# Cross-attention on one core: the K and V projections as four column tiles of 32 in place of whole 128-column matmuls

## The diff under test

`project_k` and `project_v` put out each 128-column matmul as four matmuls with 32 weight columns each, into PSUM rows 0, 32, 64 and 96 of the same bank. Each of the four streams as many columns as the whole one did.

```diff
+        COLUMN_TILES = [slice(32 * n, 32 * n + 32) for n in range(4)]
...
             def project_k(b, par, c, out=MISC):
 
-                mm(bank(out), wkv[0:DC + 1, 0:D], ctxT[0:DC + 1, par, c * CW:(c + 1) * CW], start=True,
-                   stop=True).then_inc(k_proj, 1)
+                for cols in COLUMN_TILES:
+                    last = mm(ps[cols, out, :], wkv[0:DC + 1, cols], ctxT[0:DC + 1, par, c * CW:(c + 1) * CW],
+                              start=True, stop=True, skip_group_check=True)
+                last.then_inc(k_proj, 1)
 
             def project_v(b, par, c, out=MISC):
 
                 for t in range(CH):
                     k = CH * c + t
-                    last = mm(ps[:, out, bass.ts(t, P)], ctxT[0:DC + 1, par, k * P:(k + 1) * P],
-                              wkv[0:DC + 1, D:2 * D], start=True, stop=True)
+                    for cols in COLUMN_TILES:
+                        last = mm(ps[cols, out, bass.ts(t, P)],
+                                  ctxT[0:DC + 1, par, k * P + cols.start:k * P + cols.stop], wkv[0:DC + 1, D:2 * D],
+                                  start=True, stop=True, skip_group_check=True)
                 last.then_inc(v_proj, 1)
```

## What the kernel has to compute

```python
def xattn(q, kv, Wq, bq, Wk, bk, Wv, bv, Wo, bo, scale):   # q: layernorm(x), 4 x 128 x 128; kv: ctx, 4 x 2048 x 96
    qh = heads(q @ Wq + bq)        # 16 heads of 8
    kh = heads(kv @ Wk + bk)       # the K projection:  4 batches x 2048 keys x 128
    vh = heads(kv @ Wv + bv)       # the V projection
    scores = einsum('bhqd,bhkd->bhqk', qh, kh) * scale
    return einsum('bhqk,bhkd->bhqd', softmax(scores), vh) @ Wo + bo

x = x + xattn(layernorm(x), ctx, ...)
x = x + gru_causal_attention_and_glu(layernorm(x))
x = x + mixture_of_8_experts(layernorm(x))
```

## Baseline

| | |
|---|---|
| time, median of 3 runs | 278.03 us (276.93 to 278.74) |
| the profiled execution: own time, span | 278.9 us, 277.1 us |
| TensorE matmuls (PE) | 255.1 us busy (92%), 3555 |
| TensorE weight loads (PEld) | 193.5 us busy (70%), 3555 |
| ScalarE (ACT) | 174.9 us busy (63%), 248 |
| VectorE (DVE) | 123.5 us busy (45%), 349 |
| chain that ended last | PE 70%, issue 9%, ACT 8%, DVE 8% |
| in it, by line | values L1129 19%, scores L1115 14%, experts L1395 8%, exponentials L539 7%, V chunks L1066 6%, K chunks L1059 5% |
| exponential L539 | 128 of them, mean 1025 ns |
| weight load of V chunks L1066 (128 columns) | mean 200 ns |
| weight load of values L1129 (9 columns) | mean 91 ns |
| copy of a K chunk, L693 | mean 691 ns |

### Its profile

The page is one execution under the profiler, slowest core; times in us unless marked ns, Lnnn a source line. Parts: engine busy times, 40 slices in busy tenths (PEclk is TensorE's granted clock), DMA queues, the critical chain, the costliest instruction groups (busy, mean ns, idle before and its releaser), DMA issues.

```text
span 277.1 us, 8268 instructions
## 1 busy us (share of the span) xinstructions
PE 255.1 (92%) x3555; PEld 193.5 (70%) x3555; DVE 123.5 (45%) x349; ACT 174.9 (63%) x248; POOL 36.4 (13%) x70
## 2 busy tenths in 40 slices
PE   7887999997999899999998899998898899989996
PEld 2445866764678667668776567777798558979996
DVE  5796156101742001684435006556775405673122
ACT  6457467897676987676888798875343462405442
POOL 4511002303000021010011330101101350010000
PEclk9999899999999999999999999999999999999999
DMA  7359995996059700005988500000000000000000
GB/s 214 87 95 208 226 243 156 186 207 176 0 95 208 161 2 2 2 2 104 213 173 358 226 5 2 2 2 2 0 1 2 1 2 2 0 5 16 0 2 19
DMA packets 4941, 23.63 MB, mean 85 GB/s; under 512 B 1347, under 2 KB 2212, under 8 KB 2788
## 3 DMA queue, kind: packets, MB, share of 16 engines
q1 hardware_dynamic: 4500, 22.83, 34.1%
q10 hardware_dynamic: 402, 0.23, 0.3%
HBM read 9.17 MB, written 0.26 MB: 34 GB/s over the span
## 4 chain that ended last, share of the span: by engine, by line
PE 70%; issue 9%; ACT 8%; DVE 8%; DMA 2%; POOL 1%; SPq 1%; POOLq 0%; ACTq 0%; DVEq 0%
PE ps L1129 19%; PE ps L1115 14%; PE ps L1395 8%; ACT probs L539 7%; PE ps L1066 6%; PE ps L1059 5%; PE ps L1301 3%; PE ps L1375 2%; DMA ctxT<-in_ctx 2%; PE ps L1377 2%; PE ps L1376 2%; PE ps L1314 1%; PE ps L1342 1%; PE ps L1191 1%; DVE klo L670 1%
## 5 line engine op out<-in xcount | busy, mean ns | idle before, releaser
L539 ACT ACTIVATE probs<-ps 128x1024 f32<-128x1024 f32 x128 | 123.2, 1025 | 37.4 <-PE ps L1115 37.4
L1129 PE MATMUL ps<-probs,vx 128*9 128x128 f32 x2048 | 68.4, 274 | 2.8 <-ACT probs L539 1.4
L1129 PEld LDWEIGHTS ps<-probs,vx 128*9 128x9 f32 x2048 | 50.2, 91 | 18.8 <-issue 8.9
L1115 PE MATMUL ps<-qx,kx 64*128 64x256 f32 x512 | 53.4, 315 | 6.2 <-ACT probs L539 6.1
L1115 PEld LDWEIGHTS ps<-qx,kx 64*128 64x128 f32 x512 | 36.0, 185 | 24.7 <-ACT probs L539 15.3
L594 ACT ACTIVATE hid<-ps 128x256 f32<-128x256 f32 x64 | 22.7, 385 | 18.9 <-PE ps L1377 18.8
L1395 PE MATMUL ps<-w,hid 128*128 128x128 f32 x256 | 32.1, 277 | 0.1
L1395 PEld LDWEIGHTS ps<-w,hid 128*128 128x128 f32 x256 | 30.3, 192 | 1.5 <-issue 1.4
L1375 PE MATMUL ps<-tThi,w1hi 128*128 128x256 f32 x64 | 19.7, 307 | 1.0 <-ACT hid L594 0.4
L1014 DVE SCALAR_TENSOR_TENSOR y<-ps,gates,y 128x128 f32<-128x128 f32 x32 | 9.8, 347 | 22.6 <-PE ps L1395 22.5
L1066 PE MATMUL ps<-wkv,ctxT 97*128 97x128 f32 x128 | 18.6, 293 | 0.8 <-ACT qs_rep L526 0.8
(11 more groups left out here) (223 smaller groups left out, 267.6 us busy)
## 6 DMA issues: line engine op xcount, KB each, us to landing
kx<-khi SPq DMA_DIRECT2D x32, 256.0 KB, 5.2
kx<-klo SPq DMA_DIRECT2D x16, 256.0 KB, 5.2
w<-in_w SPq DMA_DIRECT2D x2, 2048.0 KB, 10.8
ctxT<-in_ctx SPq DMA_DIRECT2D x3, 768.0 KB, 8.0
kx<-kx SPq DMA_DIRECT2D x1, 1024.0 KB, 10.0
wa<-in_wa SPq DMA_DIRECT2D x1, 960.0 KB, 8.7
ctxT<-in_ctx SPq DMA_DIRECT2D x2, 384.0 KB, 5.5
xb<-in_x SPq DMA_DIRECT2D x1, 256.0 KB, 3.3
```

The source lines that it names most:

```text
L539: nc.scalar.activation(probs[:, m % NBUF_P, :].rearrange("p (a n) -> p a n", a=2), score_buf(m), ACT.Exp).then_inc(probs_ready, 1)
L1115: last = mm(ps[:, 2 * (m % 2) + half, bass.ts(n, PT)], kx[rows, par, g, k:k + P], qx[rows, par, g, 0:PT], start=True, stop=True)
L1129: last = mm(ps[32 * i:32 * i + VW, PO + par, bass.ts(g, T)], vx[:, par, 2 * t + n, GH * g + i, :], probs[:, m % NBUF_P, bass.ts(i // 2 * 4 ...
```

## Expected

TensorE was taken as the limit where chunks stand; 19 x 0.20 = 3.8 us, plus about 0.2 us from batch 0's V chunks, less 0.1 us for VectorE, gave 278.0 - 3.9 = 274.1 us, between 271.5 and 277.5.

## On the chip

Slower: a run takes 1.2% more time than it did.

| | before | after |
|---|---|---|
| time, median (range) | 278.03 us (276.93 to 278.74) | 282.13 us (279.67 to 282.89), 5 runs |
| ratio to before, 95% interval | | 1.012 (1.0075 to 1.0165) |
| span of the profiled execution | 277.1 us | 281.0 us |

The kernel became 1.2% slower. The prediction was 274.1 us. The medians in this document are over all runs; the ratios leave disturbed runs out, and of the kernel with V tiled alone, whose profiled execution is a disturbed one, only the places of the stalls are read, not their sum.

The account below looks back on a forecast made before the run.

Parts of the forecast that it names:

- TensorE's own work: Chunk plus values behind it, batches 1 to 3: 1.86 us in place of 2.04 (K) or 2.08 (V).
- a change between row tiles, whole matmuls and column tiles: Scores, chunk, values: two changes of shape become one, each read as 0.12 to 0.19 us.
- Its rival: V records cost 50 ns, not 31: 0.6 us more per V chunk, near 283 us; slower by over 1%: 0.08.
- The step that failed: Chunk pairs in batches 1 to 3: TensorE's savings shorten the kernel directly, until a pair falls to 2.05 us.
- A gain of 3.9 us: Whole kernel: 19 chunks at 0.20 us, 3.8 us, about 0.2 us from batch 0's V chunks, less 0.1 us.
- A smaller miss: VectorE's K-chunk copy and low part, an estimated 1.4 us, barely fit within 1.54 us; 0.1 us taken off.

Follow-up runs that it names:

- run 84: Not a follow-up run: the words say TensorE had run 84 matmuls and loads in the kernel before, where the kernel after ran 131 in 2 us.

## Looking back

### Why the prediction was wrong

What it said on TensorE's own work held for the chunks that did not wait for VectorE. It read from the chain that a change between row tiles, whole matmuls and column tiles costs 0.12 to 0.19 us, and priced a tiled chunk at 0.99 us and the values behind it at 0.87 us, in place of 1.05 or 1.09 and 0.99; the kernel after has 0.99 to 1.01 and 0.88. Its rival, that loads of 32 weight columns would not hide behind the streams of the other tiles, did not come: 32 records of a V chunk took 1.01 us, 32 ns each, while a load lasts 113 ns. That the time came out near the 283 us of this rival is chance. The Trainium skill, page "TensorEngine Tiling (Array Packing)", section "Key Properties", says that changing the tiling mode drains TensorE and that different tiles load and multiply in parallel. By both, the trace agrees: 0.99 us against 0.88 us for the same values with and without a change ahead of them, and the 32 ns.

**The step that failed** was the sentence that what TensorE saves in a pair of steps shortens the kernel directly. The sum had no term for the supply of instructions. A tiled V chunk has 64 matmul and load records where a whole one has 16, a tiled K chunk 16 where a whole one has 4, and the chunks stand between values, which have 64 per pair of steps. Around 84 to 86 us TensorE ran 131 matmuls and loads in 2 us, where it had run 84 before. Its instructions arrive in blocks of 256. With little on the DMA queues (behind the stops that ended at 45.81 and 72.22 us) the next block's transfer began 1.7 and 2.1 us after TensorE had entered a block. A transfer took about 1 us, and where TensorE stood waiting, the first instruction ran 1.4 to 1.6 us after it: some 4.2 us in all. In the three blocks that ended in a stop the transfer began 6.7, 5.4 and 3.3 us after the entry, with the DMA engines at least 92% busy. Before, transfers of blocks began 6 to 9 us apart beside the chunks (36.4, 43.7 and 49.8, then 76.8, 85.6 and 91.6 us), which covered this; now TensorE gets through a block in 4.4 to 7.1 us there, its stops not counted.

**The main cause of the slower kernel** is therefore that instruction blocks come late: stops of 2.16, 0.47 and 1.37 us, 4.0 us in all, in the profiled execution, where the kernel before had one of 0.99 us. The values around each stop took 0.2 to 0.4 us more besides (0.66 + 0.41 us for 32 records at the first, in place of 0.88; 0.8 us in all). This is shown, not only argued: with every tile kept and only three weight loads (1.2 MB) issued some 30 us later, idle time on "issue" ahead of values fell from 4.9 to 0.3 us and the ratio to the kernel before from 1.012 to 0.9925, while the same move in the kernel with whole chunks gave 1.0028. With V alone tiled, a stop of 2.02 us came exactly one block of 256 instructions away from where the 2.16 us one had been; with K alone tiled, a quarter as many added instructions for as many chunks, there was none over 0.4 us among the values.

A gain of 3.9 us was forecast and the span grew by 3.9 us, so 7.8 us have to be found. Late blocks give about 3.8 of them: 4.0 us of stops and 0.8 for the values around them, less the 0.99 us stop that fell away. The rest is in the three points that follow, and 0.85 us came back where batch 1 begins.

**The clock** has nearly as large a part, up to 3 us of the 7.8 (an estimate from the two stretches below). Behind the stop of 2.16 us, and in the kernel with V alone tiled behind one of 2.02 us, the granted clock fell from 2.4 to 1.2 GHz for a few microseconds; behind stops of 1.37 and 0.51 us it did not. That the stop brought the fall is argued from these cases and not shown. At the lower level a K chunk and its values took 1.44 + 1.68 us in place of 1.06 + 0.88, about 1.2 us for that one pair. A second such stretch, near 203 us in the experts, cost up to 1.7 us. It stands far from any stop, and the kernel with the loads moved had one in the tail too, while those with K alone tiled and with more instructions at the start did not in their profiled executions. What brings it is open. All five executions tell the same: their mean clocks were 0.976 to 0.994, four of them 0.982 or less, and at the same mean clock the tiled kernel took 1 to 2 us more than the kernel before (282.2 against 280.4 us at 0.982, that on another chip; 279.7 against 277.3 to 278.9 at 0.994), in place of the 4.1 us between the medians.

**The start** lost 0.9 us: TensorE stood still for 0.98 us in place of 0.10 ahead of the first scores, behind a branch that its sequencer now reaches only when the array has run dry. With 102 more instructions ahead of it, which shifts the blocks, the stop stayed at the same matmul (1.1 us), so it is no late block. With V tiled, the many short instructions ahead of the branch leave the sequencer no lead; this is read from where the branch stands in eight traces, and no run tested it alone.

**A smaller miss:** the prediction took 0.1 us off for VectorE, which must copy a K chunk and subtract its high part within 1.54 us. It needed a little more. Five chunks that stood right behind a K chunk waited 0.07 to 0.09 us and then took 1.06 to 1.08 us instead of 0.99 or 1.01, about 0.8 us in all. So the chunks gain about 2.8 us and not 3.8 (an estimate from the chain: 14 chunks at 0.19 us, five at 0.02), and with the 0.9 us of the start some 2 us are left where no block comes late. With the loads moved, the gain over the kernel with whole chunks was 1 to 3 us, depending on what it is compared with.

### What to carry to other kernels

Splitting matmuls into tiles can save array time and still lose, because it multiplies the instructions: put the number of instructions per microsecond beside what a block of them takes to arrive, and look at what the DMA queues carry in that stretch. A stop of an engine in the middle of a run of its own matmuls, with "issue" as the reason, that ends 1.4 to 1.6 us behind a transfer of the instruction queue and returns after a multiple of 256 instructions, is a late block; a large load moved away from it can be a cure. A stop behind a branch is not: it stays where the program has it when the blocks shift. The change of shape between row tiles, whole matmuls and column tiles is worth 0.1 to 0.2 us each time, so matmuls of one shape belong side by side.

### What the runs showed of the hardware that was not expected

- The shortest time from the entry into one block of 256 instructions to the first instruction of the next was 4.3 us (80.72 to 84.99 us in the tiled kernel with the loads moved, its transfer from 82.63 to 83.51). It was over 9 us (36.55 to 45.81 us) where the transfer started beside 1.2 MB of weight loads.
- Two stops of about 2 us among the values (2.16 and 2.02 us) were followed, 0.5 to 1.5 us after TensorE had resumed, by the lower clock level; stops of 1.37 us and less there were not. The length of the stop alone does not decide it: ahead of the first K chunk TensorE stood still for 2.5 us in the tiled kernel with the loads moved, and the clock stayed at 2.4 GHz until 28 us.
- The time of an unchanged kernel goes with its mean granted clock: of 23 runs of the kernel before on one chip, eleven with a mean clock of 0.994 averaged 277.3 us and five with 0.988 averaged 279.4 us. Differences of under 1% between two kernels are of the size of one such stretch.
- Matmuls and loads that take 32 ns each seem to leave TensorE's sequencer no lead: in four traces with tiled V chunks a branch came behind the start of the last matmul ahead of it (by 0.2 to 0.8 us), in four with whole ones ahead of that start (by 0.1 to 0.8 us).
